# A recommendation tower on one core: two ScalarE copies change places behind the last gram piece, and the dense split moves behind the sample transposes

**Trace summary.** One profiled execution on the slowest core, in us unless ns is written; L12 is line 12 of the kernel. 1 busy time (PEld: TensorE's weight loads), 2 busy tenths in 40 slices (PEclk: granted clock), 3 DMA queues, 4 the chain that ended last, 5 costly groups with the idle time before them and its releaser, 6 DMA issues.

```text
span 374.8 us, 14248 instructions
## 1 busy us (share of the span) xinstructions
PE 342.5 (91%) x6320; PEld 319.1 (85%) x6320; DVE 278.3 (74%) x676; ACT 151.3 (40%) x271; POOL 247.9 (66%) x263
## 2 busy tenths in 40 slices
PE   0887977899999999999999999999999999999877
PEld 0776866889999899988999899988999899998776
DVE  4999958895679947895779948894779848863321
ACT  3454242623445252533444252523444252625312
POOL 5877777777777777777777777777777777700000
PEclk9989898999999999999999999999999999999968
DMA  6965334332224322432223322432223322200000
GB/s 223 324 219 142 99 105 107 99 69 71 54 54 115 79 61 53 115 70 68 54 59 107 88 52 60 109 85 54 58 55 114 81 59 54 70 11 3 4 0 3
DMA packets 17117, 30.97 MB, mean 83 GB/s; under 512 B 7488, under 2 KB 9152, under 8 KB 17056
## 3 DMA queue, kind: packets, MB, share of 16 engines
q0 software_dynamic: 8192, 16.79, 17.8%
q1 hardware_dynamic: 7488, 11.76, 10.5%
q10 hardware_dynamic: 1376, 1.51, 1.3%
HBM read 30.03 MB, written 0.01 MB: 80 GB/s over the span
## 4 chain that ended last, share of the span: by engine, by line
PE 83%; DVE 9%; ACT 3%; DMA 2%; issue 2%; ACTq 0%; SPq 0%
PE tr_ps L377 39%; PE gram_ps L402 13%; PE tower_ps L424 7%; PE tr_ps L388 7%; PE tower_ps L425 6%; PE tower_ps L426 6%; DVE onehot L542 4%; DVE work L559 3%; PE tower_ps L486 2%; PE tower_ps L420 2%; DMA work<-in_lookup_tbl 2%; DVE table_lo L512 2%; ACT work L617 1%; DVE w_lo L512 1%; PE tr_ps L424 1%
## 5 line engine op out<-in xcount | busy, mean ns | idle before, releaser
L351 POOL DMA_INDIRECT rows<-in_tbl,idx x256 | 247.1, 965 | 79.6 <-issue 76.5
L542 DVE TENSOR_TENSOR onehot<-ids_bc,row_no 128x1024 fp32r<-128x1024 int16 x160 | 185.6, 1214 | 23.1 <-PE tr_ps L377 19.6
L377 PE MATMUL tr_ps<-onehot,table_hi 128*128 128x256 f32 x640 | 167.7, 299 | 15.2 <-DVE table_lo L512 13.4
L377 PE MATMUL tr_ps<-onehot,table_lo 128*128 128x256 f32 x640 | 158.9, 286 | 0.0
L377 PEld LDWEIGHTS tr_ps<-onehot,table_hi 128*128 128x128 f32 x640 | 124.5, 195 | 21.0 <-issue 13.6
L377 PEld LDWEIGHTS tr_ps<-onehot,table_lo 128*128 128x128 f32 x640 | 125.0, 195 | 0.0
L617 ACT ACTIVATE vecs<-tr_ps 128x512 f32<-128x512 f32 (+2 forms) x94 | 72.4, 772 | 103.0 <-PE tr_ps L377 92.8
L402 PE MATMUL gram_ps<-vecs 128*26 128x26 f32 x4096 | 55.7, 191 | 8.0 <-ACT work L617 6.0
L402 PEld LDWEIGHTS gram_ps<-vecs 128*26 128x26 f32 x4096 | 45.1, 103 | 20.8 <-ACT work L617 7.4
L559 DVE STREAM_TRANSPOSE work<-work 128x32 f32<-128x32 f32 x416 | 52.5, 192 | 13.9 <-ACT work L617 13.9
L617 ACT ACTIVATE work<-gram_ps 128x208 f32<-128x208 f32 x64 | 34.5, 540 | 61.9 <-PE gram_ps L402 57.3
(11 more groups left out here) (55 smaller groups left out, 250.2 us busy)
## 6 DMA issues: line engine op xcount, KB each, us to landing
work<-in_lookup_tbl SPq DMA_DIRECT2D x8, 512.0 KB, 5.9
rows<-in_tbl,idx POOLq DMA_INDIRECT x256, 2.6
ids_bc<-in_lookup_ids SPq DMA_DIRECT2D x7, 384.0 KB, 4.2
ids_bc<-in_lookup_ids SPq DMA_DIRECT2D x9, 256.0 KB, 7.6
raw_w<-in_lookup_tbl SPq DMA_DIRECT2D x2, 512.0 KB, 6.6
dense_next<-in_x_cols SPq DMA_DIRECT2D x8, 128.0 KB
raw_w<-in_w_rows ACTq DMA_DIRECT2D x3, 256.0 KB
raw_w<-in_W_top ACTq DMA_DIRECT2D x2, 256.0 KB
```

Source lines behind the costliest of these rows:

```text
L351: pool.indirect_dma_start(out=rows[s][:, f, :], out_offset=None, in_=tables[IN_SLOT[f]][:, :], in_offset=bass.IndirectOffsetOnAxis(ap=idx[ ...
L377: last = nc.tensor.matmul(tr_ps[n % 2][:, t, 0:NCOL], part[:, 2 * p + t, d * KD + k, :], onehot[:, step % RING, k, t, :], start=first_k an ...
L542: nc.vector.tensor_tensor(onehot[:, step % RING].rearrange("p k t n -> p k (t n)"), ids_bc[:, 2 * p:2 * p + 2, :].rearrange("p t n -> p (t ...
```

**Timings so far.**

| | before |
|---|---|
| median of three runs | 373.73 us |
| the profiled execution's own time | 377.3 us |
| its span in the trace | 374.8 us |
| TensorE busy | 342.5 us (91%) |
| VectorE busy | 278.3 us (74%) |
| GpSimd busy | 247.9 us (66%) |
| ScalarE busy | 151.3 us (40%) |
| TensorE busy in 194 to 236 us | 41.57 of 42.00 us, granted clock 1.00 |
| VectorE busy in 194 to 236 us | 32.89 us |
| chain that ended last | PE 83%, VectorE 9%, ScalarE 3%, DMA 2%, issue 2% |

**Computes.**

```python
# 2048 samples, 26 looked-up vectors and one dense vector of 128 each
e = jnp.stack([tbl_f[ids[:, f]] for f in range(26)], axis=1)
combined = jnp.concatenate([e, r_dense_x[:, None, :]], axis=1)
interact = jnp.einsum('bfd,bgd->bfg', combined, combined)
z = interact[:, TRIU_I, TRIU_J]                      # 351 pairs a sample
h = jnp.concatenate([z, r_dense_x], axis=1)          # 479
h = jnp.maximum(h @ W_top1 + b_top1, 0.0)            # 512
h = jnp.maximum(h @ W_top2 + b_top2, 0.0)            # 256
y = h @ W_top3
```

**Patch.** In a round's `AHEAD`, the step in which ScalarE copies the second tile's half of the first looked-up pair stood ahead of the last gram piece. It now stands behind it. The split of the dense input (high part on ScalarE, low part on VectorE) stood at the end of `AHEAD`, ahead of the second tile's sample transposes. It now stands behind them, at the end of `ROUND`. The first round takes its steps from `AHEAD` as before, still without a dense split.

```diff
             AHEAD += of(1, "first tile looked up", [r // 2]) if r % 2 else []
-            AHEAD += (of(1, "second tile looked up", [0]) if r == GR - 1 else []) + grams_of(1, r)
-        AHEAD += layer3s + of(1, "second tile looked up", [1]) + of(0, "dense parts")
-        ROUND = START + ROWS + AHEAD + samples_of(0, 1)
+            AHEAD += grams_of(1, r)
+        AHEAD += of(1, "second tile looked up", [0]) + layer3s + of(1, "second tile looked up", [1])
+        ROUND = START + ROWS + AHEAD + samples_of(0, 1) + of(0, "dense parts")
...
-                 + [step for step in AHEAD if step[0] >= 0 and step[1] != "dense parts"]
+                 + [step for step in AHEAD if step[0] >= 0]
```

**Effect.** New time over old: 0.989, so faster.

The changed kernel took 370.66 us (median of 16 runs, 369.25 to 373.73), the kernel before 375.0 us (16 runs, 372.96 to 376.72). The ratio is 0.989, with a 95% interval of 0.987 to 0.992: 1.1% faster, or 4 us.

The account below looks back on a forecast made before the run. TensorE was taken to set the time, held by VectorE once a round. Removing the hold less the swap's price, 0.93 - 0.25 = 0.68 us over five to six rounds, saves 3.4 to 4 us: 370.3 us, between 368.9 and 372.6.

Parts of the forecast that it names:

- The hold: Third lookup and pause before layer 1: VectorE holds TensorE 0.61 + 0.32 = 0.93 us a round, and this should vanish.
- the price of the swap: Next row transposes, waiting for the half pair's later copy, start up to 0.34 us later; 0.25 us a round taken.
- VectorE's lead: Sample transposes begin 1.2 us earlier, split costs 0.35 us behind them; 0.9 earlier plus TensorE 0.25 later, 1.15 us distance.
- Nothing later in a round waits: Rest of a round, after the hold: nothing there waits, so the 0.68 us gained a round is kept.
- The sum: Per round 0.93 - 0.25 = 0.68 us, in five to six rounds: 3.4 to 4 us, a little less for the first.
- The other side: Hold is TensorE's fixed cost; only later row transposes remain, 7 x 0.34, ending 376.1 us; slower by over 0.5%: 0.05.
- The later reload of the dense input: Dense input's reload starts some 2.4 us later, yet its next reader came 5 us after it before the change.

**Why the prediction was right.**

It named 370.3 us (368.9 to 372.6) and faster; 370.66 us was measured. The mechanism was right. The hold and the price of the swap were both put somewhat too small, and the claim that the rest of the round stays as it was held only as a sum.

**The cause.** Once a round TensorE was held by VectorE, and the dense split that VectorE had ahead of its sample transposes kept it back. That split waits for its high part, the last of five copies in ScalarE's list at that point, until 195.65 us in the round that was read, and the transposes behind it began at 196.00 us, while their own input had been ready since 195.05 us. So VectorE was late with the one-hots that it makes at 1.15 us each, and TensorE went through its third lookup at their pace, in 4.35 instead of 3.74 us; then layer 1 waited for VectorE's split of the last pair rows. With the dense split moved behind the transposes and nothing else changed, the kernel took 370.59 us, ratio 0.989 (0.985 to 0.993), the same as the whole change at 370.66. With the copies swapped and nothing else it took 375.07, ratio 1.000 (0.998 to 1.003). With the whole change and 1.34 us more of VectorE's work in each steady round it was back at 374.21 us.

**The hold read from the chain.** The prediction put the hold at 0.93 us: a third lookup of 4.35 us for products that took 3.74 us elsewhere, and a pause of 0.32 us. The lookup fell to 3.74 us and the pause to nothing, as forecast. From the first row transposes to layer 1 a round took 14.80 us before and 13.84 us after, by the chain: 0.96 us, within 0.03 of the term. But the hold was larger than that. The chain counts a product that follows another at once only from the other's end; by the timeline layer 1's first product started 14.78 us behind the row transposes before and 13.65 us after, 1.13 us earlier. The part that the chain leaves out stands in the next stretch (below).

**VectorE's lead.** The prediction gave the transposes 1.2 us and took 0.35 us back for the split behind them, 0.9 us net, plus TensorE's later start: 1.15 us of new distance, over the hold, so the hold vanishes. It did. Measured from TensorE's row transposes, VectorE's last pair split ended at 14.68 us before and 13.43 us after, 1.25 us of new distance in the round that was read; 1.13 us of it went into layer 1's earlier start, and 0.12 us are left as slack.

**The price of the swap.** The prediction took 0.25 us for the row transposes, which now wait for ScalarE to copy the half pair second. It came out at 0.34 us a round (17.18 to 17.52 us from the second tile's row transposes to the next round), with TensorE idle for 0.34 us ahead of them; against the kernel with the dense split alone it is 0.37 us. The forecast averaged two cases seen before: ScalarE's first copy began 0.12 us behind layer 3's first product in one round (151.83 and 151.71 us) and 0.42 us behind it in the next (194.20 and 193.78 us), and only the second case pays in full. After the change every one of the five rounds was of the second case. Why, no run shows.

**"Nothing later in a round waits."** The part with layer 1 and the gram pieces took 9.92 us in both kernels, so the sum holds, but by two effects that the prediction didn't see. Layer 1's first product takes 0.12 us in the chain where TensorE runs into it without a pause, and 0.35 us behind one, so the change won 0.23 us there. The four gram pieces between took 3.91 us in the mean of the five rounds instead of 3.63 us (the last section). Where a short pause stays, only the second effect acts: with the dense split far earlier and the copies as before, 0.89 us went out of the stretch to layer 1 and 0.23 us came back in the next.

**The sum.** Forecast: 0.93 - 0.25 = 0.68 us a round. Measured: 0.96 - 0.34 = 0.62 us. With the end and the first round it makes 4.1 us; the forecast had 3.4 to 4 us. That the forecast time of 370.3 us came within 0.4 us of the measured 370.66 is in part luck: it was counted down from 373.73 us, the median of three runs of the kernel before, where sixteen gave 375.0, and the gain between the medians was 4.3 us and not 3.4.

**The other side.** It would have ended slower if the slow third lookup had been a fixed cost of TensorE's. The added VectorE work, which brought 4.41 and 0.30 us back without touching TensorE's steps, rules that out.

**The later reload of the dense input** cost nothing, as forecast: it was issued at 194.22 us and its next reader on ScalarE ran at 197.51 us with no idle time before it (in the kernel before, 196.11 and 201.59 us).

**What to carry to other kernels.**

An engine that is 99% busy can still be held: compare the same group of products at different places of a round, since 0.61 us of the hold stood in the trace as slower products and only 0.32 us as idle time. In an in-order list of steps, put a step that waits for another engine behind the steps whose input is already there. And when two moves are made together, try each alone: here one of them made the gain, and the other brought nothing alone (375.07 us), because VectorE waited as before, and nothing on top (370.66 against 370.59 us), because the 0.29 us a round that it won around layer 1 were lost again, 0.37 us, ahead of the row transposes.

**What was not expected of the hardware.**

The 64 small products of a gram piece (26 columns each, granted clock 1.00) do not have one price. The timeline of TensorE in the kernel before shows the first piece behind layer 1 in two rounds, one after the other, with the same hold ahead of each (third lookup 4.41 and 4.35 us, pause 0.30 and 0.32 us):

```profile
169.11 0.98 PE L402 MATMUL gram_ps<-vecs 128*26 128x26 f32 x64
...
211.21 0.75 PE L402 MATMUL gram_ps<-vecs 128*26 128x26 f32 x64
```

In the changed kernel, the first of these stands behind a lookup at its usual 2.07 us for 16 products, and the second behind layer 1; neither has a hold ahead of it:

```profile
185.76 0.73 PE L402 MATMUL gram_ps<-vecs 128*26 128x26 f32 x64
...
205.97 0.98 PE L402 MATMUL gram_ps<-vecs 128*26 128x26 f32 x64
```

And in the kernel with the added VectorE work:

```profile
215.01 0.73 PE L404 MATMUL gram_ps<-vecs 128*26 128x26 f32 x64
217.30 0.73 PE L404 MATMUL gram_ps<-vecs 128*26 128x26 f32 x64
```

So a product took 11.4 ns (0.73 us over 64) in some pieces and 15.3 ns (0.98 us over 64) in others. At the two ends this goes with the hold: behind layer 1 the pieces with complete records took 0.73 to 0.74 us with the added VectorE work and 0.96 to 0.99 us in the changed kernel, and from the one to the other the stretch to layer 1 grew by 1.08 us while the next, with layer 1 and the four pieces, shrank by 0.45 us. But the hold alone does not decide it. In the kernel before, that next stretch took 9.81 to 9.82 us in three of five rounds and 10.05 to 10.10 us in two, with holds alike to 0.05 us. With the copies swapped alone, the rounds with the shorter hold had the shorter stretch (9.81 us, against 10.05 to 10.08). In the means of five rounds a part of what the removed hold gave was lost again in the small products behind it. What decides their price was not tried: no run changed the number of products in a piece or what stands ahead of them, so the cause stays open.
